# High halves of the second key operand moved by SBUF-to-SBUF transfers in a two-layer decoder

## The chip, the cores and the metric

The kernel runs on the eight cores of one Trainium2 chip. The sixteen sequences are split two to a core, and no core waits for another. The time is the device time of the slowest core in microseconds (us). PE is TensorE, PEld its weight loads, DVE is VectorE, ACT is ScalarE, POOL is GpSimd, SP is SyncE, which here only starts DMA transfers.

## The reference

Two decoder layers of width 128 on 256 positions; each is self-attention, cross-attention to a context of 1601 rows, and a feed-forward part, each followed by a layer norm. The part that matters here is the cross-attention of layer 0, with 16 heads of 64 dimensions:

```
q = (x @ Wq).reshape(B, N, 16, 64).transpose(0, 2, 1, 3)
k = (context @ Wk).reshape(B, M, 16, 64).transpose(0, 2, 1, 3)
v = (context @ Wv).reshape(B, M, 16, 64).transpose(0, 2, 1, 3)
sim = jnp.einsum('bhid,bhjd->bhij', q, k) * 64 ** -0.5
attn = jax.nn.softmax(sim, axis=-1)
out = jnp.einsum('bhij,bhjd->bhid', attn, v)
```

N is 256 and M is 1601.

## The kernel before

**Stages.** The program is a row of blocks: attention with rotary embedding (rope), the 64-dimension cross-attention (`wide_attention`), the second self-attention (chunked), the second cross-attention (cross), the experts. Only the code of `wide_attention` is changed.

**Pairs.** The wide stage handles the 16 heads two at a time. With two sequences that makes 16 pairs, numbered G = 8b + p (b the sequence, p the pair in it). This text calls them pair 0 to pair 15.

**Two key operands.** Keys and queries are held as fp16 high and low halves. `K1` (tile `keys`, four slots of pairs) has for each head of the pair the high half of its 64 dimensions on 64 partitions and the low half on the other 64. `K2` (tile `wide_whole`, two slots, `p % 2`) has the high half again on the same partitions, and on the others zeros and two rows of ones that add the row maxima. Its high halves are a copy of those in `K1`, on the same partitions: 64 partitions of 1601 fp16 numbers for each of the two heads. `copy_high` makes that copy on ACT, in four pieces of columns with two instructions each (L1501), eight instructions a pair. In the lists of units the pieces are called `C2`, four in each pair, and they are for the pair after.

**What a pair runs.** There are KT = 13 tiles of 128 keys (the last has 65). For tile t, `scoresT` does four matmuls into one of two banks (L1380 with `K1`, L1381 with `K2`), ACT takes the exponentials of all 512 columns (L1483), and `weigh` multiplies them by the values (L1393). `scoresT` of a tile waits until the exponentials of the tile two before are done, since it takes their bank. POOL adds up the exponentials (L1549), in the last two pairs together with DVE (L1641, L1644).

**Units beside the tiles.** The function `units(p, b)` gives a list, and `share` cuts it into 13 parts, one behind each tile, by the number of units alone. The same list is walked by PE, ACT and DVE. An "A" unit is a quarter of the scores of one head for the pair two further on (PE L1359, into one of two score banks) and its maximum over the columns by DVE (L1581); there are 16 of them a pair. "MT" turns the row maxima and adds them to the queries of the next pair. "FG" closes the pair before (PE L1406, then DVE L1606 and L1608). "K" makes a quarter of the keys of the pair three further on (PE L272, ACT L300 for the high half, DVE L324 for the low half), "Q" its queries, "V" a tile of the values. A unit that is in the list takes a place in `share` on every engine, also where that engine does nothing for it: a `C2` unit is work for ACT alone.

**Semaphores.** PE's first `scoresT` of a pair waits for `MT` of the pair before and for all four pieces of `K2` (`k2_ready`). ACT overwrites a slot of `K2` only when `scoresT` of the pair that had it is through (`t_full`). SP issues eleven weight loads at the head of the stage, and later the transfers that lay out the queries of the chunked stage.

## Time and profile before

| | |
|---|---|
| median of 3 runs | 889.03 us (887.49 to 889.76) |
| the profiled execution | 887.22 us |
| its span on the slowest core (core 1) | 885.4 us |
| spans of the eight cores | 882.5 to 885.4 us |
| busy over the span: PE, DVE, ACT, POOL | 84%, 73%, 62%, 46% |
| the wide stage: first `scoresT` to the last | about 151 to 508 us |

All times of rows are of core 1 in the profiled execution, in us from the start of its span. "Idle before" is time in which an engine did nothing just before an instruction, with the name of what ended it. PE's matmuls overlap, so PE counts as busy until the tail of a matmul has left; a wait of PEld (the weight load that must come first) shows a stall earlier and longer than the idle time of PE does. A pair's end is taken from the exponentials of its 65-row tile on ACT.

### The profile page before, as it was taken

To read this page: it belongs to the slowest core of one execution; us is meant where nothing else is said; L and a number is where in the kernel's file an instruction comes from. 1 tells how busy PE (TensorE), PEld (TensorE's weight loads), DVE (VectorE), ACT (ScalarE), POOL (GpSimd) and SP (SyncE) were. 2 spreads that over 40 slices of the span, in tenths; PEclk is the share of its full clock that TensorE was granted. 3 is DMA by queue.
4 is the path that set the end of the run, shared out by engine and by line. 5 is a ranking of instruction groups with operands and counts; after the bars stand their busy time and mean duration, and the time that the engine had idled before them with its cause. 6 is when DMAs were issued, how large, how long until landed. Compare 5 with 4: busy or idle time off the path is not lost. (4 is left out here: it accounts for less than half of the span.)

```text
span 885.4 us, 16135 instructions; the slowest of 8 cores (882.5 to 885.4 us)
## 1 busy us (share of the span) xinstructions
PE 745.4 (84%) x5660; PEld 360.5 (41%) x5660; DVE 643.6 (73%) x1349; ACT 546.1 (62%) x1030; POOL 410.4 (46%) x353
## 2 busy tenths in 40 slices
PE   2677875898889999999979965895899999998795
PEld 1333431344444555655535643442233333332342
DVE  2666867788887888788875747886887888981334
ACT  2244672477778788688758401590277777677694
POOL 4613430566666666666667724643022226300363
PEclk9989995899999999999999986897599999999798
DMA  6010102000000000000000001100010002100000
GB/s 178 21 33 6 29 1 73 1 1 1 1 1 1 1 1 1 1 1 1 1 1 1 15 2 37 25 2 12 1 34 29 28 28 60 37 1 1 1 1 12
DMA packets 17518, 15.14 MB, mean 17 GB/s; under 512 B 4596, under 2 KB 13558, under 8 KB 17438
## 3 DMA queue, kind: packets, MB, share of 16 engines
q1 hardware_dynamic: 14800, 11.65, 4.7%
q10 hardware_dynamic: 2638, 2.46, 1.0%
q8 instruction: 45, 0.74, 0.3%
q14 instruction: 35, 0.29, 0.1%
HBM read 12.27 MB, written 0.26 MB: 14 GB/s over the span
## 5 line engine op out<-in xcount | busy, mean ns | idle before, releaser
L1549 POOL TENSOR_TENSOR wide_acc<-wide_acc,exps 128x512 f32<-128x512 f32 (+1 forms) x164 | 209.4, 1277 | 91.9 <-ACT exps L1483 79.8
L1024 ACT ACTIVATE exps<-banks 128x512 f32<-128x512 f32 (+1 forms) x272 | 154.7, 603 | 108.8 <-PE banks L936 106.8
L1581 DVE TENSOR_REDUCE wide_mpart<-banks 128x1 f32<-128x400 f32 (+1 forms) x256 | 138.6, 572 | 49.1 <-PE banks L1359 37.4
L1483 ACT ACTIVATE exps<-banks 128x512 f32<-128x512 f32 (+1 forms) x208 | 122.2, 597 | 71.6 <-PE banks L1381 59.9
L1113 DVE TENSOR_REDUCE cross_mpart<-banks 128x1 f32<-128x400 f32 (+1 forms) x256 | 132.3, 568 | 31.7 <-PE banks L913 28.1
L1393 PE MATMUL banks<-exps,values 128*64 128x256 f32 (+1 forms) x832 | 111.4, 392 | 0.0
L1359 PE MATMUL banks<-keys,wide_Q 128*128 128x400 f16 (+1 forms) x256 | 85.6, 356 | 28.6 <-DVE wide_mpart L1581 20.9
L1380 PE MATMUL banks<-wide_Q,keys 128*128 128x256 f16 (+1 forms) x416 | 103.5, 276 | 3.5 <-ACT exps L1483 1.9
L1381 PE MATMUL banks<-wide_Q,wide_whole 128*128 128x256 f16 (+1 forms) x416 | 103.3, 276 | 0.0
L913 PE MATMUL banks<-keys,queries_apart 128*128 128x400 f16 (+1 forms) x256 | 84.6, 365 | 12.7 <-PEq L866 8.6
L936 PE MATMUL banks<-queries_apart,keys 128*128 128x512 f16 (+1 forms) x208 | 79.8, 391 | 5.7 <-DVEq L1138 2.8
L480 POOL TENSOR_TENSOR keys<-cross_raw,cross_hi 128x512 f16<-128x512 f32 (+1 forms) x32 | 30.2, 946 | 115.6 <-ACT cross_hi L473 115.2
L324 DVE TENSOR_TENSOR keys<-banks,keys 64x512 f16<-64x512 f32 (+1 forms) x128 | 73.4, 573 | 13.1 <-ACTq L301 9.6
L300 ACT ACTIVATE keys<-banks 64x512 f16<-64x512 f32 (+1 forms) x128 | 63.9, 499 | 27.1 <-PE banks L272 25.6
L1501 ACT ACTIVATE wide_whole<-keys 64x512 f16<-64x512 f16 (+1 forms) x128 | 68.7, 537 | 6.8 <-PEq L866 4.1
L949 PE MATMUL banks<-exps,values 128*32 128x256 f32 (+1 forms) x832 | 67.5, 397 | 0.0
L1393 PEld LDWEIGHTS banks<-exps,values 128*64 128x64 f32 (+1 forms) x832 | 51.4, 136 | 36.6 <-issue 19.1
L1359 PEld LDWEIGHTS banks<-keys,wide_Q 128*128 128x128 f16 x256 | 23.7, 98 | 82.8 <-DVE wide_mpart L1581 56.5
L281 PE MATMUL banks<-wide_wv_parts,contextT 128*128 128x512 f16 (+1 forms) x156 | 44.2, 395 | 10.0 <-DVEq L1150 3.3
L1380 PEld LDWEIGHTS banks<-wide_Q,keys 128*128 128x128 f16 (+1 forms) x416 | 41.5, 100 | 25.4 <-ACT exps L1483 6.9
L913 PEld LDWEIGHTS banks<-keys,queries_apart 128*128 128x128 f16 x256 | 22.9, 99 | 70.5 <-DVE cross_mpart L1113 48.3
L1381 PEld LDWEIGHTS banks<-wide_Q,wide_whole 128*128 128x128 f16 (+1 forms) x416 | 41.5, 100 | 15.6 <-issue 0.5
(232 smaller groups left out, 1163.4 us busy)
## 6 DMA issues: line engine op xcount, KB each, us to landing
moe_whole<-in_moe_w SPq DMA_DIRECT2D x16, 256.0 KB, 3.2
wide_whole<-in_ctx ACTq DMA_DIRECT2D x1, 768.0 KB
wide_whole<-in_ctx SPq DMA_DIRECT2D x1, 768.0 KB
wide_whole<-in_wide_wk ACTq DMA_DIRECT2D x1, 512.0 KB, 5.9
wide_whole<-in_wide_wv ACTq DMA_DIRECT2D x1, 512.0 KB, 8.4
queries_apart<-room SPq DMA_DIRECT2D x32, 16.0 KB, 1.8
room<-in_wide_wq SPq DMA_DIRECT2D x1, 512.0 KB, 4.1
wide_wo<-in_wide_wo SPq DMA_DIRECT2D x1, 512.0 KB, 4.1
```

The lines of the kernel that those rows point to most:

```text
L324: nc.vector.tensor_tensor(K1[o, u[1] % 4, i, a:z], M(b, u)[r, 0:z - a], K1[r, u[1] % 4, i, a:z], ALU.subtract)
L913: last = nc.tensor.matmul(out[:, 0:z - a], QZ[:, par, 4 * g + j, t * 128:t * 128 + 128], KO[:, par, g, a:z], start=True, stop=True, skip_g ...
L936: nc.tensor.matmul(psB[0:kn[kt], i], KO[:, par, g, kt * 128:kt * 128 + kn[kt]], QZ[:, par, 4 * g + 2 * i:4 * g + 2 * i + 2, :], start=True ...
L1024: nc.scalar.activation(P[0:kn[kt], (g * STEPS + s) % 8].rearrange("p j q -> p (j q)"), psB[0:kn[kt], s % 2], ACT.Exp, scale=SCALE).then_in ...
L1113: nc.vector.tensor_reduce(mpart[:, t, j, part:part + 1], k.ps[:, score_banks[ch % AB], 0:cuts[part + 1] - cuts[part]], AX.X, ALU.max).then ...
L1359: nc.tensor.matmul(k.ps[:, SCORE_BANKS[ch % AB], 0:z - a], Q1[:, p % 4, i, t * 128:t * 128 + 128], K1[:, p % 4, i, a:z], start=True, stop= ...
L1380: nc.tensor.matmul(out, K1[:, p % 4, i, ks], Q1[:, p % 4, i, :], start=True, stop=False, skip_group_check=True)
L1381: last = nc.tensor.matmul(out, K2[:, p % 2, i, ks], Q2[:, p % 4, i, :], start=False, stop=True, skip_group_check=True)
L1393: last = nc.tensor.matmul(psO[i * DQ:(i + 1) * DQ, 0:S], V[0:kn[t], t, (2 * p + i) * DQ:(2 * p + i + 1) * DQ], P[0:kn[t], (p * KT + t) % 8 ...
L1483: nc.scalar.activation(P[0:kn[t], (p * KT + t) % 8].rearrange("k i q -> k (i q)"), psB[0:kn[t], (p * KT + t) % 2], ACT.Exp, scale=SCALE).t ...
L1549: nc.gpsimd.tensor_tensor(out[0:kn[t]], out[0:kn[t]], exps_of(p, t)[0:kn[t]], ALU.add).then_inc(p_summed, 1)
L1581: nc.vector.tensor_reduce(mpart[:, t, 1 - i, part:part + 1], k.ps[:, SCORE_BANKS[ch % AB], 0:cuts[part + 1] - cuts[part]], AX.X, ALU.max). ...
```

## The change

ACT no longer copies. SP starts two transfers a pair, one for each head, from `K1` to `K2`, each 64 partitions of 1601 fp16 numbers. Those of pairs 0 and 1 stand at the head of SP's list, the others behind the weight loads, ahead of the transfers for the chunked queries. Each waits for the keys' high halves and for `scoresT` of the pair that had the slot. `k2_ready` becomes two semaphores, one a slot. The units `C2` are gone from the lists, so a list is four shorter and `share` cuts it elsewhere, on all engines.

```diff
     NK, DQ, NP, HB = NKC, 64, 8, 2
-    KT, kn, kcuts = CKT, CKN, CCUTS
+    KT, kn = CKT, CKN
...
         if not (last and p == 7):
             u[2:2] = [("MT", p)]
-            for i in range(4):
-                u[3 + 3 * i:3 + 3 * i] = [("C2", p, i)]
...
             def _(sp):
+                def copy_high(G):
+
+                    b, p = G // NP, G % NP
+                    sp.wait_ge(made.hi_ready, b * 32 + p * 4 + 4)
+                    if G < 2:
+                        sp.wait_ge(k2_set, G + 1)
+                    if due((G - 1) * KT):
+                        sp.wait_ge(t_full, (G - 1) * KT)
+                    for i in range(HB):
+                        r = slice(i * DQ, (i + 1) * DQ)
+                        sp.dma_start(K2[r, p % 2, i, :], K1[r, p % 4, i, :]).then_inc(k2_ready[p % 2], 16)
+
+                for G in range(2):
+                    copy_high(G)
                 for t, src in loads:
                     sp.dma_start(t[:], src).then_inc(w_ld, 16)
                 later.load(sp)
+                for G in range(2, NB * NP):
+                    copy_high(G)
                 for g in range(later.groups):
                     later.spread(sp, 0, g)
...
-                        pe.wait_ge(k2_ready, G * 4 + 4)
+                        pe.wait_ge(k2_ready[p % 2], (G // 2 + 1) * 32)
...
-                    a, z = kcuts[c], kcuts[c + 1]
-                    for i in range(HB):
-                        r = slice(i * DQ, (i + 1) * DQ)
-                        last = nc.scalar.activation(K2[r, p % 2, i, a:z], K1[r, p % 4, i, a:z], ACT.Copy)
-                    last.then_inc(k2_ready, 1)
...
-                for c in range(4):
-                    copy_high(0, 0, c)
-
```

ACT in pair 1, from behind the first piece of new keys to the last full tile. `exps<-banks` are the exponentials, `keys<-banks` the high halves of new keys, `wide_whole<-keys` the copies into `K2`. Before:

```order
L1483 ACTIVATE exps<-banks 128x512 x2
L1501 ACTIVATE wide_whole<-keys 64x512 x2
L1483 ACTIVATE exps<-banks 128x512 x3
L300 ACTIVATE keys<-banks 64x512 x2
L1483 ACTIVATE exps<-banks 128x512
L1501 ACTIVATE wide_whole<-keys 64x512 x2
L1483 ACTIVATE exps<-banks 128x512
L300 ACTIVATE keys<-banks 64x512 x2
L1483 ACTIVATE exps<-banks 128x512
L300 ACTIVATE keys<-banks 64x65 x2
L1483 ACTIVATE exps<-banks 128x512 x2
L1501 ACTIVATE wide_whole<-keys 64x512 x2
```

The same stretch now:

```order
L1499 ACTIVATE exps<-banks 128x512 x5
L300 ACTIVATE keys<-banks 64x512 x2
L1499 ACTIVATE exps<-banks 128x512 x2
L300 ACTIVATE keys<-banks 64x512 x2
L1499 ACTIVATE exps<-banks 128x512 x2
L300 ACTIVATE keys<-banks 64x65 x2
```

The copies are gone, and the last two pieces of new keys stand two exponentials apart where they stood one apart.

DVE in pair 1, from the queries' low halves (`wide_Q<-banks,wide_Q`) to the maxima's end. `wide_mpart<-banks` are the maxima of score quarters, `keys<-banks,keys` the low halves of new keys, `wide_Q<-banks` the turned row maxima, `wide_rsum` and `queries_apart` the end of the pair before. Before:

```order
L1581 TENSOR_REDUCE wide_mpart<-banks 128x1
L324 TENSOR_TENSOR keys<-banks,keys 64x512 x2
L1581 TENSOR_REDUCE wide_mpart<-banks 128x1
L1599 COPY wide_Q<-banks 64x256 x2
L1581 TENSOR_REDUCE wide_mpart<-banks 128x1 x3
L1606 RECIPROCAL wide_rsum<-banks 128x256
L1608 TENSOR_TENSOR queries_apart<-wide_oT,wide_rsum 128x256
...
L324 TENSOR_TENSOR keys<-banks,keys 64x512 x2
L1581 TENSOR_REDUCE wide_mpart<-banks 128x1
L324 TENSOR_TENSOR keys<-banks,keys 64x65 x2
L1581 TENSOR_REDUCE wide_mpart<-banks 128x1 x4
L1585 TENSOR_REDUCE wide_mfull<-wide_mpart 128x4
```

Now:

```order
L1580 TENSOR_REDUCE wide_mpart<-banks 128x1 x2
L324 TENSOR_TENSOR keys<-banks,keys 64x512 x2
L1580 TENSOR_REDUCE wide_mpart<-banks 128x1 x2
L1598 COPY wide_Q<-banks 64x256 x2
L1580 TENSOR_REDUCE wide_mpart<-banks 128x1 x2
L1605 RECIPROCAL wide_rsum<-banks 128x256
L1607 TENSOR_TENSOR queries_apart<-wide_oT,wide_rsum 128x256
...
L324 TENSOR_TENSOR keys<-banks,keys 64x512 x2
L1580 TENSOR_REDUCE wide_mpart<-banks 128x1 x2
L324 TENSOR_TENSOR keys<-banks,keys 64x65 x2
L1580 TENSOR_REDUCE wide_mpart<-banks 128x1 x2
L1584 TENSOR_REDUCE wide_mfull<-wide_mpart 128x4
```

The maxima stand in twos between the other work, where single ones and runs of three and four stood. The same happens in pairs 2 to 4. In pairs 6 to 11 the sequence of DVE is the same as before, and the units only stand behind other tiles.

## Rows read from the trace of the kernel before

**Rows 1.** Busy time by stretch: one pair each (1, 7, 14, 15)

```profile
core 1: us, PE busy (x) PEld busy (x) DVE busy (x) ACT busy (x) POOL busy (x), PEclk, DMA share, GB/s
...
178.50:200.50 22.00, 19.83 (x141) 10.81 (x140) 18.59 (x36) 16.33 (x31) 14.95 (x13) 1.00 0.00 1
...
314.50:336.90 22.40, 21.81 (x153) 12.03 (x152) 19.58 (x36) 18.68 (x37) 15.16 (x13) 1.00 0.01 1
...
474.40:491.40 17.00, 15.64 (x192) 8.97 (x195) 10.34 (x15) 11.97 (x23) 9.29 (x8) 1.00 0.00 1
491.40:507.80 16.40, 16.40 (x268) 10.13 (x260) 13.97 (x12) 7.88 (x15) 13.85 (x8) 1.00 0.10 19
```

**Rows 2.** Groups by line, 151 to 508 us: count, busy us, mean ns, idle before

```profile
L1581 DVE TENSOR_REDUCE wide_mpart<-banks 128x1 f32<-128x400 f32 x240 | 130.2, 572 | 47.8 <-PE banks L1359 37.0 <-DVE wide_MX L1591 0.3
L1483 ACT ACTIVATE exps<-banks 128x512 f32<-128x512 f32 (+1 forms) x208 | 122.2, 597 | 71.6 <-PE banks L1381 59.9 <-issue 5.7 <-POOL wide_acc L1549 2.3
...
L1501 ACT ACTIVATE wide_whole<-keys 64x512 f16<-64x512 f16 (+1 forms) x120 | 64.4, 537 | 2.6
```

**Rows 3.** Waits of PE, 151 to 508 us: total, times, longest

```profile
PE banks L1359 <- DVE wide_mpart L1581: 19.5, 34, 1.8
PE banks L1380 <- ACT exps L1483: 1.9, 6, 0.6
...
PE banks L1406 <- POOL wide_acc L1549: 0.7, 2, 0.4
```

**Rows 4.** Waits of PE's weight loads, 151 to 508 us

```profile
PEld banks L1359 <- DVE wide_mpart L1581: 49.2, 87, 2.0
...
PEld banks L1380 <- ACT exps L1483: 6.9, 16, 0.9
...
PEld banks L1393 <- ACT exps L1483: 1.3, 6, 0.2
...
PEld banks L1359 <- ACT values L304: 0.6, 1, 0.6
```

**Rows 5.** Timeline in pair 14: start, length, engine, line, idle before

```profile
481.27 1.27 ACT L1501 ACTIVATE wide_whole<-keys 64x512 f16<-64x512 f16 x2
...
482.56 1.09 ACT L1483 ACTIVATE exps<-banks 128x512 f32<-128x512 f32 x2
...
483.22 0.28 PE L1380 MATMUL banks<-wide_Q,keys 128*128 128x256 f16 x1 [0.61 <-ACT exps L1483]
...
485.62 0.28 PE L1380 MATMUL banks<-wide_Q,keys 128*128 128x256 f16 x1 [0.24 <-ACT exps L1483]
```

**Rows 6.** Waits of weight loads for ACT in pair 14, then in pair 15

```profile
PEld banks L1380 <- ACT exps L1483: 2.1, 4, 0.9
...
PEld banks L1380 <- ACT exps L1483: 2.3, 6, 0.4
```

**Rows 7.** Timeline of ACT at the head of the stage

```profile
139.12 4.41 ACT L1501 ACTIVATE wide_whole<-keys 64x512 f16<-64x512 f16 x8 [4.09 <-PEq L866]
152.18 0.60 ACT L1483 ACTIVATE exps<-banks 128x512 f32<-128x512 f32 x1 [8.64 <-PE banks L1381]
```

**Rows 8.** DMA issues: KB each, median us from issue to landing

```profile
queries_apart<-room SPq DMA_DIRECT2D x8, 64.0 KB, 2.1
...
room<-in_rope_wq SPq DMA_DIRECT2D x1, 256.0 KB, 7.0
```

**Rows 9.** Waits of PE for maxima in pair 1, then in pair 2

```profile
PE banks L1359 <- DVE wide_mpart L1581: 1.5, 3, 0.9
...
PE banks L1359 <- DVE wide_mpart L1581: 2.4, 4, 1.2
```

**Rows 10.** The page's GB/s line: traffic in 40 equal slices of the span

```profile
GB/s 178 21 33 6 29 1 73 1 1 1 1 1 1 1 1 1 1 1 1 1 1 1 15 2 37 25 2 12 1 34 29 28 28 60 37 1 1 1 1 12
```

**Rows 11.** Row of DVE maxima in the cross stage, 560 to 700 us

```profile
L1113 DVE TENSOR_REDUCE cross_mpart<-banks 128x1 f32<-128x400 f32 x121 | 62.0, 568 | 17.9 <-PE banks L913 16.3
```

More of the change, by code:

```diff
@@ L329, in wide_context @@
     made.load, made.load_next, made.load_weights = load, load_next, load_weights
-    made.K1, made.V, made.whole, made.wl_ready = K1, V, whole, wl_ready
+    made.K1, made.V, made.whole, made.wl_ready, made.hi_ready = K1, V, whole, wl_ready, hi_ready
     return made
@@ L412, in wide_operands @@
     made.K1, made.K2, made.Q1, made.Q2, made.V, made.k2_set, made.set_queries = context.K1, K2, Q1, Q2, context.V, k2_set, set_queries
+    made.hi_ready = context.hi_ready
     return made
@@ L1233, in wide_attention @@
     besides = {5: others[:1], 6: others[1:3], 7: others[3:5]}
-    NO_BANK = ("EN", "FN", "A", "C2")
+    NO_BANK = ("EN", "FN", "A")
     def units(p, b):
@@ L1334, in wide_attention @@
         p_summed, d_summed = sem("exps_summed"), sem("exps_summed_by_vector")
-        mx_ready, ot_ready, k2_ready = sem("max_ready"), sem("oT_ready"), sem("k2_ready")
+        mx_ready, ot_ready = sem("max_ready"), sem("oT_ready")
+        k2_ready = [sem(f"k2_ready{i}") for i in range(2)]
         x1_ready, x2_ready, ve_ready, rstd_ready = sem("x1_ready"), sem("x2_ready"), sem("var_ready"), sem("rstd_ready")
@@ L1491, in copy_out @@
                     nc.scalar.activation(oT[:], psO[:, 0:S], ACT.Copy).then_inc(ot_ready, 1)
-                def copy_high(G, p, c):
-                    if due((G - 1) * KT):
-                        act.wait_ge(t_full, (G - 1) * KT)
-                    if G < 2 and c == 0:
-                        act.wait_ge(k2_set, G + 1)
-                    a, z = kcuts[c], kcuts[c + 1]
-                    for i in range(HB):
-                        r = slice(i * DQ, (i + 1) * DQ)
-                        last = nc.scalar.activation(K2[r, p % 2, i, a:z], K1[r, p % 4, i, a:z], ACT.Copy)
-                    last.then_inc(k2_ready, 1)
                 def unit(b, u):
@@ L1523, in body @@
                             for u in share(us, t):
-                                if u[0] == "C2":
-                                    copy_high(b * 8 + p + 1, (p + 1) % 8, u[2])
-                                else:
-                                    unit(b, u)
+                                unit(b, u)
                 over_batches(body)
@@ L1654, in unit @@
                         end(b, b - 1, b * 8 + p - 1, (p - 1) % 8, u)
-                    elif u[0] not in ("C2", "FT"):
+                    elif u[0] != "FT":
                         made.dve(dve, b, u)
```

## The prediction

> **What bounds the kernel now.** I first read busy time by stretch, cut at the pairs of the wide stage [rows 1]. The TensorE clock is granted in full from pair 1 on, and the stage falls into three parts. In pair 1, and in the three alike behind it, PE is busy 19.8 of 22.0 us and DVE 18.6: the two run nearly level, with ACT at 16.3. In pairs 6 to 11, where tiles of values are made too, PE is busy 21.8 of 22.4 us (the row of pair 7), so it is all but full. At the end, in pair 14, all engines have slack. ACT is nowhere the fullest engine. The copies that go are 8 before and 120 inside the stretch from 151 to 508 us; those 120 are 64.4 us of ACT [rows 2]. They cannot be worth that much: the stage can only shrink by time in which PE stood still.
>
> So I next read who ended PE's idle time [rows 3]. Over the whole stretch of 357 us it is 19.5 us in 34 places for DVE's maxima, 1.9 us in 6 places for ACT's exponentials and 0.7 us in 2 places for POOL's sums. The same view for the weight loads [rows 4] gives an upper end, as a load may stand while the last matmul still streams: 49.2 us for the maxima, 6.9 us for the exponentials ahead of `scoresT`, 1.3 us ahead of `weigh`, 0.6 us for ACT's copy of a values tile. From the other side, ACT itself waited 59.9 us for PE ahead of its exponentials, and DVE 37.0 us [rows 2]. The picture is of a PE that is the bound, held up by DVE at times and by ACT seldom.
>
> **Part 1, the copies off ACT.** They lie beside PE's work except where an exponential comes late. That is plain in pair 14 [rows 5]: two copies of 1.27 us together end at 482.54, the exponentials follow at 482.56, and `scoresT`, which needs the first of them, starts at 483.22 after PE has been idle for 0.61 us. The next such place is 2.40 us later, with 0.24 us. Two exponentials and a piece of copies are 1.09 + 1.27 = 2.36 us of ACT, just the beat of 2.40 us, so ACT sets the pace there. In pair 14 the loads waited 2.1 us in 4 places [rows 6]; the idle time of PE in it is about half of that. In pair 15 there are no copies, and the loads still waited 2.3 us for exponentials [rows 6], in places of at most 0.4 us. These stay. So of the 6.9 us at `scoresT` no more than 6.9 - 2.3 = 4.6 us can go. The six places ahead of `weigh`, 1.3 us, are 0.2 us each, what PE needs there anyway; I leave them out. With the values tile's 0.6 us the upper end is 5.2 us; the lower end is the idle time of PE, 1.9 us. At 483.22 PE lost somewhat more than its idle time, because its last matmul's tail was still counted as busy. Half-way between the ends is 3.55 us; I take 3.2 us, a little below, since most of the 16 stalls of the loads left PE no idle time at all. What is late next is DVE in pairs 6 to 13, and PE itself in pair 14.
>
> The 8 copies ahead of pair 0 cost nothing now: they run from 139.12 to 143.53 and the first exponential comes at 152.18, released by PE [rows 7]. Nothing is gained by taking them away.
>
> **Part 2, the transfers.** Each is 64 x 1601 x 2 bytes = 205 KB, and two a pair, 32 in all. They need to land before the first `scoresT` of their pair. Their slot is free, and they start, when `scoresT` of the pair two before is through, so they have a whole pair: some 22 us in most pairs, and 17 us at the least, in pair 14 [rows 1]. No row has a transfer from SBUF to SBUF of this size. The nearest are 2.1 us for 64 KB within SBUF and 7.0 us for 256 KB in the crowd of loads at the start [rows 8]. I bound two transfers between 2.1 and 14 us, twice the slowest of these; even 14 us is covered. For pair 0 the cover is shorter: SP starts its list with the block, ACT's first copy at 139.12 marks that time, and `scoresT` comes about 12 us later, just before the exponential of 152.18 [rows 7]. 4 to 6 us, what the rows suggest for two, is covered there; at 14 us it would cost 2 us. So the transfers add 0, with 0 to 2 us as bounds. If the cover were gone altogether, each pair would pay some 5 us. Behind the first four transfers on SP stand the eleven weight loads, which are used 60 us and more later; behind the last stand the transfers of the chunked queries, which wait for units late in pair 14, and the copy for pair 15 is started at the beginning of that pair. Neither moves.
>
> In the Trainium skill, SBUF — State Buffer, section "Door 1: The DMA port swizzle", a transfer on 64 partitions reaches only as many ports as one on 32, half of the 16, and section "The DMA setup-cost knee" adds a fixed cost of roughly 2 us; my estimate from that page is 2 + 205 / 218 = 2.9 us for one. This speaks against cutting the copy by heads, but by that rule too the pair's copies would land within 6 us, and the sum would be the same.
>
> **Part 3, the lists.** Without `C2` a list has 23 units where it had 27 (pairs 1 to 4), 27 for 31 (pairs 6 to 11). PE and DVE did nothing for `C2`, so for them the place of all other units shifts against the tiles. In pairs 1 to 4 DVE's maxima come in twos between other work, and the last run before the row maxima is two where it was four. PE has two banks for scores: it runs ahead by two quarters and then waits for DVE. An even spacing lowers that wait. In pairs 1 and 2 PE lost 1.5 and 2.4 us to it [rows 9], and pairs 3 and 4 are like them, out of the 19.5 us [rows 3]; DVE has only 22.0 - 18.6 = 3.4 us of slack a pair [rows 1], so most of the wait stays. I take 0.4 us a pair, 1.6 us in all. In pairs 6 to 11 the order is the same, but the quarters of scores stand two behind some tiles where there was one and a `C2`; no change, to within a few tenths of a us each. In pair 14 "FG" comes two tiles later, so that POOL's sum is ready and its share of the 0.7 us [rows 3] goes; 0.3 us. The bounds: at best half of DVE's 19.5 us goes, 10 us; at worst 11 us are added, by the mechanism of the slower rival below.
>
> **The sum.** 3.2 + 0 + 1.6 + 0.3 = 5.1 us less. The profiled execution took 887.22 us, its span 885.4 us, and 1.8 us lie around it, which stays. That gives 882.1 us for such an execution. The median of the runs is 1.8 us above it, so the forecast for the median is 889.03 - 5.1 = 883.9, rounded to **884.0 us**, 0.57% less. A measurement of this kernel can tell some 0.3% from no change, which is 2.7 us.
>
> **The rivals.**
>
> *DVE takes over all of it (no change).* The places where ACT was late are next to places where DVE is late, and where DVE's maxima end PE's wait a little after ACT did, only the name of the wait changes. For it: waits for DVE are seven times those for ACT in the weight loads' view, 49.2 to 6.9 us [rows 4]. Against it: pair 14 takes no maxima of its own, and the 2 us there are ACT's alone. It would give about 1 to 2 us less, 887.5 us. Chance 0.26.
>
> *The spacing helps a lot.* If the even spacing takes half of DVE's 19.5 us [rows 3], the sum is 3.2 + 10 = 13 us, 876 us. For it speaks that the two engines in pairs 1 to 4 both have slack, so the wait is one of order, not of capacity; against it that nothing changes in order in pairs 6 to 11 and that pair 0, which has many of the waits, keeps its runs of three. Chance 0.07.
>
> *Slower: score quarters in twos behind a tile.* Where `C2` stood, the cut by count now puts two A units behind one tile: twice in each of pairs 6 to 11 (tiles 5 and 10), and once or so in each of the other pairs up to 13, some 20 places. If DVE is in a block of other work then, PE waits for a maximum of 0.57 us [rows 2] before it can go on to `scoresT`, and the exponentials behind that come late. That is 20 x 0.57 = 11.4 us at worst, less the 3.5 us of ACT and POOL: 8 us more, 897 us. It outweighs the gain from 3.5 / 20 = 0.18 us a place, and shows as slower by 0.3% from (3.5 + 2.7) / 20 = 0.31 us a place. Against it: DVE waited 37.0 us for PE ahead of maxima [rows 2], so it is often free, and each doubled A is one fewer behind some other tile. Chance 0.07.
>
> *The transfers slow the engines.* 32 x 205 KB = 6.6 MB cross SBUF while PE, ACT and DVE read it. In the cross stage, at 28 to 60 GB/s [rows 10], a maximum of 400 columns took 568 ns, against 572 ns at 1 GB/s in the wide stage [rows 2, 11]. The new load is 410 KB in 22 us, 19 GB/s. So this costs nothing that can be seen. If every PE, ACT and DVE instruction in the 5 us of each transfer were 5% slower, it would be 16 x 0.25 = 4 us, and the result 888. Chance 0.03. By the Trainium skill, SBUF — State Buffer, section "SBUF: two separate sides", engines and DMA have ports of their own and cannot slow each other; the two durations agree with it.
>
> *The copy does not come off the path, or lands late.* Chance 0.01.
>
> **How the numbers follow.** The forecast, 3 to 9 us less, has 0.56. With 0.26 for no change, 0.07 for much less, 0.07 for slower by order, 0.03 for the transfers and 0.01 for the rest they make 1. Faster by over 0.3% is the forecast and the large gain, 0.63 less a margin for its lower edge, 0.60. Slower by over 0.3% is most of the slower cases, 0.08. The rest, 0.32, is within 0.3%. The range of 8 in 10 must take in the no-change case up to its upper half and the bounds of the parts: 889 - 11 = 878 at the low end; at the high end 889 + 1.5 = 890.5.
>
> **What would show it.** In the profile after, ACT's busy time falls by the copies' time, about 69 us with the 8 at the head, and PE's does not change. The waits of weight loads for exponentials fall to about those of pair 15; the stretch of pair 14 shortens by 1 to 2 us. First `scoresT` stays where it is, and no wait of PE names a transfer. Transfers land in 2 to 6 us. PE's wait for maxima in pairs 1 to 4 falls slightly; if it rises, part 3 was wrong in sign. The prediction is wrong if the stage from the first `scoresT` to the last shortens by less than 2 or more than 10 us, or if time moves outside of the wide stage.

## The result and the profile after

The changed kernel takes 884.64 us (median of 6 runs), the kernel before 888.72 us in the 6 runs that stand beside it. The ratio is 0.9958, with a 95% interval of 0.9940 to 0.9976: 3.7 us less, between 2.1 and 5.3. One of the six executions of each kernel was some per cent longer, with a lower granted clock on one die; such executions stand in the medians and not in the ratios, and the one experiment whose profiled execution was of this kind is read on core 6, of the other die. The profiled execution took 885.08 us, its span on the slowest core (core 0) 883.3 us.

Busy time by stretch, one pair each as in [rows 1] (pairs 1, 7, 14, 15):

```profile
core 0: us, PE busy (x) PEld busy (x) DVE busy (x) ACT busy (x) POOL busy (x), PEclk, DMA share, GB/s
178.70:201.20 22.50, 19.78 (x141) 10.71 (x140) 18.71 (x34) 12.63 (x24) 13.63 (x11) 1.00 0.08 19
313.40:335.50 22.10, 21.84 (x154) 12.08 (x153) 18.89 (x36) 14.72 (x29) 15.29 (x13) 1.00 0.08 20
472.60:487.90 15.30, 15.16 (x184) 9.47 (x188) 11.70 (x17) 7.56 (x15) 9.03 (x7) 1.00 0.11 28
487.90:504.10 16.20, 16.20 (x245) 9.93 (x244) 13.17 (x11) 7.71 (x14) 12.66 (x9) 1.00 0.09 19
```

ACT is 3.7 to 4.4 us less busy in each of the first three stretches. PE's busy time has hardly moved; pair 14 has gone from 17.0 to 15.3 us, pair 15 from 16.4 to 16.2, pair 7 from 22.4 to 22.1. Pair 1 has become longer, 22.0 to 22.5 us.

Groups by line from 151 to 505 us, the answers to two rows of [rows 2]:

```profile
L1580 DVE TENSOR_REDUCE wide_mpart<-banks 128x1 f32<-128x400 f32 x240 | 129.7, 571 | 46.2 <-PE banks L1375 35.8 <-issue 0.5
L1499 ACT ACTIVATE exps<-banks 128x512 f32<-128x512 f32 (+1 forms) x208 | 122.3, 597 | 117.9 <-PE banks L1397 109.6 <-issue 5.5 <-POOL wide_acc L1548 1.1
```

ACT waits 109.6 us for PE ahead of its exponentials where it waited 59.9: of the 64.4 us freed in this stretch, 49.7 have become this one wait. Single instructions keep their length: 571 ns for a maximum, 597 ns for an exponential.

Waits of PE over the same stretch, the answer to [rows 3]:

```profile
PE banks L1375 <- DVE wide_mpart L1580: 21.5, 37, 1.5
PE banks L1383 <- DVE wide_MX L1590: 1.5, 1, 1.5
PE banks L1396 <- DVEq L1599: 0.7, 1, 0.7
```

and of its weight loads, the answer to [rows 4]:

```profile
PEld banks L1375 <- DVE wide_mpart L1580: 48.5, 80, 1.9
...
PEld banks L1396 <- ACT exps L1499: 3.5, 9, 0.4
...
PEld banks L1409 <- ACT exps L1499: 2.1, 10, 0.2
```

PE no longer stands idle for an exponential at all (1.9 us before). The loads wait 3.5 us for them where they waited 6.9, and the longest such wait is 0.4 us, not 0.9. DVE's share is as it was. In pair 14, the stretch of [rows 5], the timeline after reads (start, length, engine, line, idle before):

```profile
478.75 1.09 ACT L1499 ACTIVATE exps<-banks 128x512 f32<-128x512 f32 x2 [1.34 <-PE banks L1397]
...
480.10 0.28 PE L1396 MATMUL banks<-wide_Q,keys 128*128 128x256 f16 x1
...
480.74 1.16 ACT L1499 ACTIVATE exps<-banks 128x512 f32<-128x512 f32 x2 [0.91 <-PE banks L1397]
...
482.20 0.28 PE L1396 MATMUL banks<-wide_Q,keys 128*128 128x256 f16 x1
```

Here ACT waits for PE, about 1 us each time, and PE's `scoresT` of two tiles comes every 2.10 us, where it came every 2.40 us with ACT setting the pace.

The transfers, in the view of DMA issues, with the issues on SP at the head of the stage:

```profile
wide_whole<-keys SPq DMA_DIRECT2D x32, 200.1 KB, 3.1
```

```profile
140.38 2.52 SPq L1351 DMA_DIRECT2D wide_whole<-keys  x4
142.95 0.59 SPq L1356 DMA_DIRECT2D wide_wo<-in_wide_wo  x1
```

A transfer of 205 KB lands 3.1 us after its issue. The first four are issued by 142.90 us, and the first exponential on this core starts at 153.41.

**A ruler that is finer than the total.** The total varies by some 3 us from run to run, mostly by when the wide stage begins. The time within the stage varies less. I take the stage from the first exponential of pair 0 to the start of the 65-row exponential of pair 15, and the end of a pair from its own 65-row exponential. For pair 14 before, from ACT's timeline of [rows 7] carried on:

```profile
474.34 0.59 ACT L1483 ACTIVATE exps<-banks 65x512 f32<-65x512 f32 x1
491.28 0.59 ACT L1483 ACTIVATE exps<-banks 65x512 f32<-65x512 f32 x1 [1.64 <-PE banks L1381]
```

491.28 - 474.34 = 16.94 us. Read in this way on core 0, in us, each kernel's one profiled execution:

| kernel | stage | pair 0 | 1 | 2 | 3 | 4 | 5 | 6 | 7 | 8 | 12 | 13 | 14 | 15 |
|---|---|---|---|---|---|---|---|---|---|---|---|---|---|---|
| before | 354.6 | 25.5 | 22.0 | 22.3 | 22.2 | 22.0 | 25.6 | 21.9 | 22.4 | 22.2 | 23.8 | 20.8 | 16.9 | 16.2 |
| changed | 350.7 | 25.3 | 22.6 | 22.0 | 22.0 | 22.0 | 23.9 | 22.3 | 22.1 | 22.0 | 24.3 | 20.3 | 15.3 | 16.2 |

On cores 0, 3 and 6 the stage reads 354.5 to 354.8 before and 350.3 to 350.7 after, and over all eight cores 354.5 to 355.3 and 350.3 to 350.8, so it can tell some 0.5 us. In these two kernels only pair 0 differs between cores by more than 0.2 us; in one experiment it does so by 1.6 us. Pairs 1 to 15 alone are 329.1 to 329.3 us before and 325.4 to 325.5 us after, on every core. The stage accounts for the whole: 3.9 us here, 3.7 us in the total. It comes from pair 5 (1.7), pair 14 (1.6), pair 13 (0.5), and smaller gains, less 0.4 to 0.6 us each that pairs 1, 6 and 12 lose.

**The granted clock in the ruler.** In pairs 1 to 15 of both kernels the granted TensorE clock is 1.00 on all cores, the full level of 2.4 GHz, so the gain there owes nothing to it. In pair 0 it is partly at the other level, 1.2 GHz, in both (0.87 before and 0.85 after, as means over the pair on core 0). In several experiments it also falls inside a later pair, on some cores and not on others. Here is pair 2 of one program, the lists of the change with ACT's copies (second experiment below), on core 0 and then on core 1:

```profile
200.90:226.10 25.20, 21.45 (x140) 11.40 (x140) 19.42 (x36) 16.86 (x33) 15.19 (x13) 0.93 0.01 1
...
201.60:225.20 23.60, 19.86 (x141) 10.75 (x140) 19.45 (x36) 16.76 (x33) 15.23 (x13) 1.00 0.00 1
```

PEclk is 0.93 and 1.00, and the pair takes 25.2 and 23.6 us. On both cores PE had stood still for 1.23 us at the head of this pair; on core 0 the clock fell just after, on core 1 it did not. Over the experiments a pair with one such fall is 0.9 to 1.7 us longer than the same pair of the same program without it. A time of a pair can be compared only together with its clock.

### The profile page after: what moved, and what is told of

Its sections match the earlier page's. It is cut to its first block and busy times, and to the rows that moved or that the text cites. A ratio compares the mean times of both kernels' runs of the same rounds, so it can differ in the third digit from the quotient of the medians.

```text
span 883.3 us, 16055 instructions; the slowest of 8 cores (878.7 to 883.3 us)
## 1 busy us (share of the span) xinstructions
PE 744.2 (84%) x5660; PEld 362.0 (41%) x5660; DVE 643.2 (73%) x1349; ACT 479.8 (54%) x902; POOL 410.3 (46%) x353
## 5 line engine op out<-in xcount | busy, mean ns | idle before, releaser
L1499 ACT ACTIVATE exps<-banks 128x512 f32<-128x512 f32 (+1 forms) x208 | 122.3, 597 | 117.9 <-PE banks L1397 109.6
L1375 PE MATMUL banks<-keys,wide_Q 128*128 128x400 f16 (+1 forms) x256 | 85.1, 356 | 31.2 <-DVE wide_mpart L1580 22.9
L1375 PEld LDWEIGHTS banks<-keys,wide_Q 128*128 128x128 f16 x256 | 23.6, 98 | 84.8 <-DVE wide_mpart L1580 55.8
L914 PEld LDWEIGHTS banks<-keys,queries_apart 128*128 128x128 f16 x256 | 22.9, 99 | 71.0 <-DVE cross_mpart L1114 48.4
L304 ACT ACTIVATE values<-banks 128x512 f32<-128x512 f32 (+1 forms) x52 | 30.8, 595 | 28.9 <-PE banks L281 28.6
```

Of the source, the lines that this page charges most:

```text
L914: last = nc.tensor.matmul(out[:, 0:z - a], QZ[:, par, 4 * g + j, t * 128:t * 128 + 128], KO[:, par, g, a:z], start=True, stop=True, skip_g ...
L1375: nc.tensor.matmul(k.ps[:, SCORE_BANKS[ch % AB], 0:z - a], Q1[:, p % 4, i, t * 128:t * 128 + 128], K1[:, p % 4, i, a:z], start=True, stop= ...
L1499: nc.scalar.activation(P[0:kn[t], (p * KT + t) % 8].rearrange("k i q -> k (i q)"), psB[0:kn[t], (p * KT + t) % 2], ACT.Exp, scale=SCALE).t ...
```

## Experiments

The theory of the prediction is that ACT's late exponentials bring two thirds and the new lists one third. Its rivals are that one of the two brings it all, that the transfers cost something, and, as it turned out, that the load on ACT never mattered and only its place did.

**Transfers, with the lists of before.** The changed kernel with the empty `C2` kept in the lists:

```diff
             u[2:2] = [("MT", p)]
+            for i in range(4):
+                u[3 + 3 * i:3 + 3 * i] = [("C2", p, i)]
```

> SP's transfers as in the changed kernel, but the empty units C2 stay in the lists, so that PE and DVE keep the order of before and only ACT is relieved. Theory A (ACT's late exponentials are two thirds of the gain, the lists one third): the stage from its first to its last exponential, 354.5 to 355.3 us before and 350.4 to 350.7 after, is 352 us here; pair 14 is shorter by 1.6 us as in the changed kernel, pairs 0 and 5 are as before. Theory B (the lists bring nearly all): 354 us, with only pair 14 shorter. Theory C (the relief of ACT brings all): 350.5 us.

Measured: ratio 0.9959 (0.9944 to 0.9974), stage 350.8 us on core 0 (349.7 and 351.2 on two others, all of it from pair 0). Pair 14 is 15.2 us, pair 5 is 24.9, pairs 7 and 8 are 22.0 and 22.1. So relieving ACT with PE's and DVE's order untouched already gives the whole gain, theory C, though not pair by pair: of pair 5's 1.7 us it gives 0.7.

**Lists of the change, copies on ACT.** The kernel before, with `C2` out of the lists and ACT's four copies of a pair behind the same tiles as before. These are tiles 3, 7, 11 and 12 in pairs 1 to 4; in pairs 6 to 11 they are 2, 5, 7 and 10, in pair 13 they are 5, 7, 8 and 10, and in pair 14 they are 4, 6, 8 and 9.

```diff
-            for i in range(4):
+            for i in range(4 if copies else 0):
                 u[3 + 3 * i:3 + 3 * i] = [("C2", p, i)]
...
                             for u in share(us, t):
+                                unit(b, u)
+                            for u in share(units(p, b, copies=True), t):
                                 if u[0] == "C2":
                                     copy_high(b * 8 + p + 1, (p + 1) % 8, u[2])
-                                else:
-                                    unit(b, u)
```

> The lists of the changed kernel for PE, DVE and ACT, but ACT makes the copies as before, behind the same tiles as before. Theory A: the stage is 353 us, pair 14 is as long as before (16.9 us) and pairs 0 and 5 are as short as after. Theory B: 351 us. Theory C: 354.5 us. If the two parts add up, the stage's gains here and in the run with the old lists sum to the 4.1 us of the whole change.

Measured: ratio 1.0077 (1.0058 to 1.0097), stage 362.5 us on core 0 and 360.5 to 363.8 us over the eight. No theory had this. Pairs 1 to 4 take 23.8, 25.2, 23.4 and 24.9 us where they took about 22. Part of it is a wait that nobody priced. The end of pair 2 in this run, around PE's first `scoresT` of pair 3:

```profile
226.06 0.59 ACT L1483 ACTIVATE exps<-banks 65x512 f32<-65x512 f32 x1
226.29 1.06 DVE L1581 TENSOR_REDUCE wide_mpart<-banks 128x1 f32<-128x400 f32 x2
226.68 0.53 ACT L1501 ACTIVATE wide_whole<-keys 64x65 f16<-64x65 f16 x2
...
227.30 0.27 PE L1380 MATMUL banks<-wide_Q,keys 128*128 128x256 f16 x1 [1.22 <-issue]
```

The last piece of the copy ends at 227.21 and PE starts at 227.30, after 1.22 us: it waited for `k2_ready`. In the stage that sums up to this (waits of PE):

```profile
PE banks L1359 <- DVE wide_mpart L1581: 21.9, 36, 1.5
PE banks L1380 <- issue: 5.4, 5, 1.2
PE banks L1380 <- ACT exps L1483: 1.5, 5, 0.5
```

5.4 us "issue" against 0.8 us before; each of the five waits ends 0.1 us behind the last piece of a copy. That is 4.6 us more, of 7.9 us that the stage grew. Most of the rest is the clock: pairs 2 and 4 are those with a fall on this core, some 1.5 us each against cores without one (25.2 to 23.6 and 24.9 to 23.4). So the new lists with ACT's copies cost some 5 us by their waits, and some 3 more by the clock that such waits can bring down. The two parts of the change do not add up: +7.9 for the lists alone, -3.8 for the transfers alone, -3.9 for both.

**No transfers from pair 2 on.** This kernel leaves out the high halves of pairs 2 to 15, so its output is not the reference's.

```diff
-                for G in range(2, NB * NP):
-                    copy_high(G)
...
-                        pe.wait_ge(k2_ready[p % 2], (G // 2 + 1) * 32)
+                        pe.wait_ge(k2_ready[p % 2], 32)
```

> The changed kernel without the transfers of pairs 2 to 15: the second key operand keeps the high halves of pairs 0 and 1, so the output is not the reference's. It shows what the transfers cost beside the other work. If they are hidden and slow nobody, the stage is 350.6 us as after, within 0.3 us. If they slow the engines or the tiles, it is shorter by 1 us or more.

Measured: ratio 0.9956 (0.9941 to 0.9971), stage 350.6 us, and every pair within 0.1 us of the changed kernel's.

**Transfers twice.**

```diff
+                    for again in range(2 if G >= 2 else 1):
+                        if again:
+                            sp.wait_ge(k2_ready[p % 2], 32 + (G // 2 - 1) * 64 + 32)
                         for i in range(HB):
...
-                        pe.wait_ge(k2_ready[p % 2], (G // 2 + 1) * 32)
+                        pe.wait_ge(k2_ready[p % 2], 32 + (G // 2) * 64)
```

> Each pair from 2 on makes its two transfers twice, the second time when the first two have landed; PE waits for all four. If the transfers are hidden and cost nothing beside other work, the stage is 350.6 us as after: four transfers take some 9 us and the shortest cover is a pair of 15.3 us. If each transfer slows the engines, the stage grows by as much as it shrinks in the run without them.

Measured: ratio 0.9969 (0.9947 to 0.9991), stage 350.7 us, pairs within 0.1 us again. The page's traffic line shows the doubled load (its slices 9 to 22 are in the wide stage), first in this run, then in the one without transfers:

```profile
GB/s 179 11 41 6 30 1 110 1 38 38 39 39 38 39 38 38 39 38 38 38 39 39 14 3 36 25 2 12 1 34 29 29 28 64 34 1 1 1 1 12
```

```profile
GB/s 179 12 41 6 30 1 110 1 1 1 1 1 1 1 1 1 2 1 1 1 1 1 14 1 37 25 2 12 1 34 29 28 28 61 37 1 1 1 1 12
```

From 1 through 19 to 38 GB/s the stage on core 0 does not move by 0.2 us. The transfers cost nothing and slow nobody.

**Transfers late.** SP starts them when twelve of the thirteen tiles of the pair before are scored:

```diff
-                    if due((G - 1) * KT):
-                        sp.wait_ge(t_full, (G - 1) * KT)
+                    if G >= 2:
+                        sp.wait_ge(t_full, (G - 1) * KT + KT - 1)
```

> From pair 2 on SP starts the transfers only when twelve of the thirteen tiles of the pair before are scored, so most of the cover is gone. A transfer lands 3.1 us after its issue and the second is issued some 0.6 us later; a tile is about 1.7 us. If a late transfer stands on PE's path in full, each of 14 pairs grows by 2 to 3 us, the stage to 380 to 390 us, and PE waits for the DMA ahead of its first scores. If other work takes the place (only the order of waits changes), it grows by less than 10 us.

Measured: 894.59 us in one execution, stage 362.0 to 363.5 us on cores 0, 3 and 6, pairs 2 to 15 longer by 0.1 to 1.3 us and mostly by 0.9. (On core 2 pair 12 has a fall of the clock and grows by 2.8 us, to a stage of 364.0 us.) That is 11 to 13 us, between the two expectations: a late transfer does stand on the path, yet PE's wait is short, as the waits of PE on core 3 show.

```profile
PE banks L1375 <- DVE wide_mpart L1580: 19.4, 33, 1.5
PE banks L1396 <- issue: 12.3, 13, 1.3
PE banks L1375 <- DMA wide_whole<-keys: 1.5, 1, 1.5
```

That is one wait in each of the 14 pairs, 13.8 us in all, 0.99 us a pair. How much cover was left, the head of pair 2 shows:

```profile
198.96 1.09 SPq L1351 DMA_DIRECT2D wide_whole<-keys  x2
...
202.80 0.27 PE L1396 MATMUL banks<-wide_Q,keys 128*128 128x256 f16 x1 [0.81 <-issue]
```

From the first issue to PE's start it is 3.84 us, of which PE was idle for 0.81. The other 3.0 us are the last tile and the quarters of scores behind it, more cover than I had counted. The cover in the changed kernel is a whole pair.

**ACT's copies for one pair.** The transfers with the old lists, but the copies for pair 15 by ACT, during pair 14, behind the tiles of before. SP leaves out the transfers of pair 15, and PE waits for ACT's four pieces in their place; the diff shows ACT's part alone.

```diff
                             for u in share(us, t):
-                                unit(b, u)
+                                if u[0] == "C2" and (b, p) == (1, 6):
+                                    copy_high(15, 7, u[2])
+                                else:
+                                    unit(b, u)
```

> Transfers with the old lists (stage 349.7 to 351.2 us, pair 14 at 15.2 us), but the copies for pair 15 are made by ACT again, during pair 14, behind the tiles of before. If pair 14's 1.7 us are the work of its own eight copies, pair 14 is 16.9 us and all others are as in the run with the old lists. If they come from elsewhere, such as POOL or the pair before, pair 14 stays at 15.2 us.

Measured: 883.60 us in one execution; pair 14 is 16.7 us, where it is 15.2 us without these copies, and pairs 1 to 13 are unchanged within 0.1 us. The 0.47 and 0.24 us idle places are back, as the timeline shows:

```profile
477.85 0.28 PE L1398 MATMUL banks<-wide_Q,keys 128*128 128x256 f16 x1 [0.47 <-ACT exps L1501]
...
478.31 1.27 ACT L1516 ACTIVATE wide_whole<-keys 64x512 f16<-64x512 f16 x2
...
479.61 1.08 ACT L1501 ACTIVATE exps<-banks 128x512 f32<-128x512 f32 x2
...
480.26 0.28 PE L1398 MATMUL banks<-wide_Q,keys 128*128 128x256 f16 x1 [0.24 <-ACT exps L1501]
```

So 1.5 us of pair 14's gain is shown to be the work of its own copies. The 0.25 us that are still gained are about the 0.27 us for which PE waited in pair 14 for POOL's sum before, and for which it waits 0.14 us here.

**ACT's copies behind earlier tiles,** 2, 5, 8 and 9, first with the lists of the change, then with those of before:

```diff
-                                if u[0] == "C2":
-                                    copy_high(b * 8 + p + 1, (p + 1) % 8, u[2])
-                                else:
-                                    unit(b, u)
+                                unit(b, u)
+                            if t in (2, 5, 8, 9) and not (b == NB - 1 and p == NP - 1):
+                                copy_high(b * 8 + p + 1, (p + 1) % 8, (2, 5, 8, 9).index(t))
```

> As the run with ACT's copies and the new lists (362.5 to 363.8 us, pairs 1 to 4 at 23.4 to 25.2 us), but the four pieces stand behind tiles 2, 5, 8 and 9, not 3, 7, 11 and 12. If the 8 us lost there came from the last pieces holding PE's first scoresT of the next pair, pairs 1 to 4 are back to 22 us and the stage is 352 to 355 us. If they came from ACT's load beside the new order of keys and maxima, the stage stays at 360 us or more.

> The kernel before with one edit: ACT makes its copies behind tiles 2, 5, 8 and 9 of a pair. No transfers, and the lists keep their empty places. If the place of the copies was what cost time and not their 69 us of ACT, the stage is 351 to 352 us and the kernel is within 0.15% of the changed one. If ACT's load counts, it is 353.5 to 354.8 us, as before.

Measured: with the new lists 884.67 us in one execution, stage 351.5 to 352.8 us, pairs 1 to 4 at 23.0, 21.9, 21.4 and 21.7 us. The 1.3 us between cores are pair 12: 24.6 us at full clock on two cores, 25.6 to 25.9 us with a fall on the other six. With the old lists ratio 1.0031 (1.0019 to 1.0042), stage 358.3 us and pairs 1 to 4 at 22.9, 22.6, 22.4 and 22.3 us. So the same 120 copies, on the same engine, make a stage of anything from 351.5 to 363.8 us, depending on where they and the units beside them stand, and on the clock (the lowest and highest stage of the cores):

| high halves copied by | lists of before | lists of the change |
|---|---|---|
| ACT, tiles of before (3, 7, 11, 12 in pairs 1 to 4) | 354.5 to 355.3 | 360.5 to 363.8 |
| ACT, tiles 2, 5, 8, 9 in every pair | 358.3 to 358.6 | 351.5 to 352.8 |
| transfers | 349.7 to 351.3 | 350.3 to 350.8 |

The run with the new lists settles its question for the last piece: moved away from the pair's end, the 8 us go, the waits at `k2_ready` and the falls of the clock in pairs 2 to 4 with them. The run with the old lists failed its expectation the other way: I thought that early was good in itself, and it costs 3.5 to 3.7 us. The place of this loss is pair 13, 24.8 us where it was 20.8; pairs 1 to 4 and 12 lose 2.5 us together, and pairs 0 and 5 give 2.6 back. Its weight loads wait longer for exponentials, 12.5 us on core 6 against 6.9 us before, and POOL's sum comes late once:

```profile
PEld banks L1359 <- DVE wide_mpart L1580: 46.7, 87, 2.5
PEld banks L1380 <- ACT exps L1483: 12.5, 25, 0.9
```

```profile
PE banks L1406 <- POOL wide_acc L1548: 2.8, 2, 2.1
```

The 2.1 us stand at the head of pair 13, where PE had waited 0.4 us for that sum before. Pair 13 on core 6, here and then in the kernel before:

```profile
450.80:475.60 24.80, 20.43 (x130) 10.70 (x129) 14.08 (x28) 12.69 (x23) 15.38 (x13) 0.86 0.01 1
...
452.90:473.70 20.80, 17.62 (x130) 9.66 (x129) 12.99 (x28) 13.11 (x26) 14.64 (x12) 1.00 0.01 2
```

ACT has no more to do in it; PE has the same 130 matmuls, 2.8 us longer, at a clock of 0.86 against 1.00. So the late sum and the two falls of the clock in this pair, the first as PE's 2.1 us of waiting end, make up most of the 4 us. Why POOL is late there I did not follow. In pairs 1 to 4 of those lists pieces of new keys, 1.2 us of ACT each, stand behind tiles 8 and 9 too, so copy, keys and exponential meet in one tile. That this costs the 1.7 us of these four pairs is likely and not shown: with the new lists, where pairs 1 to 4 lose nothing together, a copy and a piece of keys also share tiles 2 and 9. What makes one place good stays open to that extent.

**A better version, and what ACT's free time is worth.** First each pair gets the list that was shorter for it: `C2` places are kept except in pairs 5 and 13.

```diff
             u[2:2] = [("MT", p)]
+            for i in range(4 if (b, p) not in ((0, 5), (1, 5)) else 0):
+                u[3 + 3 * i:3 + 3 * i] = [("C2", p, i)]
```

> Transfers as in the changed kernel. The empty C2 places are kept in the lists of all pairs but 5 and 13, where the lists of the changed kernel were shorter in time (23.9 against 24.9 us and 20.3 against 20.7). If each pair's time belongs to its own list, the stage is 350.8 - 1.0 - 0.4 = 349.4 us, and the kernel is about 1.3 us faster than the changed one. If a pair's gain is given back by the next (the changed lists lose 0.6 us in pairs 1, 6 and 0.5 in 12), it is 350.7 us.

Measured: ratio 0.9934 (0.9918 to 0.9949), stage 350.2, 349.7 and 349.6 us. Pair 5 is 23.5, pair 13 is 20.4, but pair 6 is 22.3 where the old list had it at 21.6: it pays for its neighbour. In pairs 1 to 15 the kernel takes 324.0 us, against 325.0 with the old lists and 325.4 with the new ones: 1.0 of the 1.4 us that own lists were to bring. The whole stage is 0.5 to 1.0 us better than the change on these cores; the intervals of the totals overlap.

Then, on top of it, ACT takes a copy from DVE, the second one of the queries' high halves:

```diff
             for i in range(HB):
                 r = slice(i * DQ, (i + 1) * DQ)
+                o = slice((1 - i) * DQ, (2 - i) * DQ)
                 nc.scalar.activation(Q1[r, u[1] % 4, i, :], M(b, u)[r, 0:S], ACT.Copy)
+                nc.scalar.activation(Q1[o, u[1] % 4, i, :], M(b, u)[r, 0:S], ACT.Copy)
...
-                nc.vector.tensor_copy(Q1[o, p % 4, i, :], Q1[r, p % 4, i, :])
```

> As the hybrid lists, and ACT, not DVE, also makes the second copy of the queries' high halves (52 instructions in all, DVE about 0.3 us each, ACT 0.38 us each from PSUM). Theory 1: DVE is what PE waits for now, and the freed ACT can take work off it: of 15.6 us of DVE a fifth to a half shows, the stage is 342 to 346.5 us. Theory 2: DVE's lateness comes from the order alone, and ACT's extra work falls where PE's first scores of the pair wait for the queries: 349 to 350 us, no gain.

Measured: ratio 0.9915 (0.9902 to 0.9928), stage 345.7 us on all three cores. By its ratio it is the best kernel here, 7.6 us below the kernel before, though its interval overlaps that of the hybrid lists. The expectation had the count and the length of DVE's copies wrong and their sum right, as a row of the kernel before over the stage shows (count, busy us, mean ns):

```profile
L407 DVE COPY wide_Q<-wide_Q 64x256 f16<-64x256 f16 x26 | 15.6, 601 | 0.4
```

The stage's 4 us lie in theory 1's range. 1.4 us of them are in pairs 1 to 15, at full clock in both, and some 2.6 us in pair 0. Pair 0 on core 0, with the hybrid lists alone and then with the queries' copy on ACT:

```profile
153.20:179.50 26.30, 21.82 (x121) 10.27 (x119) 18.73 (x38) 7.92 (x14) 13.79 (x11) 0.85 0.00 1
...
150.20:173.40 23.20, 19.98 (x121) 9.69 (x119) 16.83 (x36) 8.57 (x17) 13.80 (x11) 0.93 0.00 1
```

With the hybrid lists alone PE stood still for 2.0 us in one place for a maximum, and its clock fell a second time just behind it; now no such wait in pair 0 is over 0.5 us, and the second fall is gone, so the 2.6 us are DVE's relief and the clock together. The total gained less than the stage beside the hybrid lists alone, some 1.6 us of 4; the blocks behind the stage took some back on part of the cores, which I did not follow up.

Two controls, to see if this needs the transfers. The same kernel with ACT's early copies in place of the transfers:

> As the hybrid lists with the queries' second high halves on ACT (345.7 us), but with ACT's early copies in place of the transfers. If ACT has room for both, the stage is 346 to 347 us and the transfers are not needed. If the copies use up the room that the queries' work needs, it is 349 us or more: then the transfers are worth their place only together with more work on ACT.

and the kernel before with nothing but the queries' copy moved to ACT:

> The kernel before with one edit: ACT, not DVE, makes the second copy of the queries' high halves. ACT's own copies stay where they were. If DVE's relief is worth 4 us by itself (349.7 to 345.7 us with the transfers), the stage is 350.5 us here. If it needs ACT's free time, it is 353 us or more.

Measured: ratio 1.0011 (1.0003 to 1.0020), stage 354.5 us for the first; 0.9991 (0.9982 to 1.0000), stage 351.8 to 353.1 us for the second. The second lies between its two expectations, with 2 us of its gain in pair 0 and pairs 8 to 11 up to 0.5 us longer than before; its 353.1 us belong to two cores where the clock falls in pair 12 (25.2 us against 23.7 on the other six). Pair 0 gains its 2 us or more with the transfers and without them. In pairs 1 to 15, at full clock, ACT's added work is worth 1.4 us when the copies are gone (324.0 to 322.6) and 0.6 us when they are not (329.2 to 328.6). So DVE's relief brings most of the 4 us by itself, and what it needs ACT's free time for is about 0.8 us. The first shows again how a bad place costs: 8.8 us between transfers and early copies, of which pairs 1 to 4 have 2.4, pairs 9 to 11 1.8, pair 14 1.5 and pair 12 2.1, the last with a clock of 0.93 on every core. It does not tell how much of that is ACT's load, since its copies stand behind the tiles that did badly with nearly the same lists.

## Why the prediction was right or wrong

The forecast was 884.0 us, 5.1 us less; measured were 884.64 us and 3.7 us less, inside the range. The path, the late exponentials and the hidden transfers, was right; the lists were not, and that the sum came so near is in part luck. Step by step:

**What bounds.** Right. PE is the bound, held up by DVE; 64.4 us less of ACT brought 3.9 us. ACT's waits for PE grew by 49.7 us.

**Part 1, copies off ACT, 3.2 us.** Right in mechanism, too small: 3.8 us with the old lists on core 0, and 4.2 us in pairs 1 to 15 alone (329.2 to 325.0), where the clock is full in both. The bounds of 1.9 and 5.2 us held. Pair 14 gave 1.6 to 1.7 us, 1.5 of them shown by putting the copies back. What I did not have is pair 5 (0.7 us) and pairs 2, 3, 4, 6 and 7 (0.2 to 0.4 each), where PE was idle for ACT 0.2 to 0.5 us a pair or not at all. PE's idle time for exponentials fell by 1.9 us in all, half of the gain, so that view was, as said, a lower end. The weight loads' view, which fell from 6.9 to 3.5 us, was the nearer one.

**Part 2, the transfers, 0 us.** Right, and shown three ways: none, one set and two sets of them give the same stage within 0.2 us on core 0. A transfer took 3.1 us. My estimate from the Trainium skill, SBUF — State Buffer, sections "Door 1: The DMA port swizzle" and "The DMA setup-cost knee", was 2.9 us, and the trace's 3.1 us is near it. The same page of the Trainium skill, section "SBUF: two separate sides", by which DMA and engines cannot slow each other, agrees as well: 572 ns for a maximum without transfers, 571 ns with them. The price without cover was given as some 5 us a pair. It entered no sum, and no run took all the cover away: with some 3.0 us of it left a pair paid 0.7 to 1.3 us, and 1.5 us in one. From the 3.84 us between issue and PE's start I would now estimate 3.8 us a pair without any.

**Part 3, the lists, 1.6 us less.** Wrong, in sign too. "An even spacing lowers that wait" is the step that failed. PE's waits for the maxima in pairs 1 to 4 together are 8.5 us before, 8.5 us with the transfers and the old lists, and 8.9 us in the changed kernel. Against the old lists with transfers, pair 1 is 0.6 us longer and pairs 2 to 4 are within 0.2 us. In pair 1 the waits rose from 1.5 to 2.6 us, in pair 2 they fell from 2.4 to 2.1. These are the rows of after that answer to [rows 9]:

```profile
PE banks L1375 <- DVE wide_mpart L1580: 2.6, 4, 1.2
...
PE banks L1375 <- DVE wide_mpart L1580: 2.1, 4, 0.9
```

Pairs 6 to 11, called unchanged, have pair 6 longer by 0.6 us and the others as they were. The real gain of the lists, 1.0 us in pair 5, I did not look for. There the old list puts "X" and "Q" behind one tile, and "Q" needs ACT's copy of what "X" made; the transfers alone leave that wait in place (pair 5 of the run with the old lists):

```profile
268.12 0.67 PE L366 MATMUL banks<-room 128*128 128x256 f32 x2 [0.79 <-issue]
```

The new list puts a tile between them, and the same matmul of the changed kernel starts without a wait, which is 0.8 of the 1.0 us:

```profile
270.06 1.52 PE L1409 MATMUL banks<-exps,values 128*64 128x256 f32 x12
271.51 0.70 PE L366 MATMUL banks<-room 128*128 128x256 f32 x2
```

All in all the lists changed the stage by -0.1 us on core 0, and that only through pair 0, which differs between cores; in pairs 1 to 15 they cost 0.4 us (325.0 to 325.4). The forecast was near because the first part was too small by 0.6 to 1.0 us and the third too large by 1.6 to 2.0.

**POOL in pair 14, 0.3 us.** PE's wait of 0.27 us is gone after the change, but not because "FG" comes later: it is gone with the old lists too, where pair 14 takes 15.2 us against 15.3. What is gained there comes with ACT's copies and not with the lists.

**The rivals.** DVE taking over all: refuted, though PE's idle time for maxima did rise, 19.5 to 21.5 us. Spacing helping a lot, and quarters in twos making it slower by 8 us: both refuted with transfers, where the lists cost 0.4 us. What the second feared, a list that costs 8 us, exists, but with copies on ACT and by another wait, at `k2_ready`, and the lower clock behind it. A fall of the clock was among none of the rivals; it plays no part between the two kernels of the forecast, whose pairs 1 to 15 run at 1.00. Transfers slowing the engines: refuted.

## What to carry to other kernels

A copy that sits in an engine's in-order queue can cost far more or less by its place than its length tells: here the same copies on ACT made a stage of 351.5 to 363.8 us, and the transfers a stage of 349.7 to 351.3 with the old list or the new one. So when work goes from an engine to a DMA queue, try also whether a better place on the engine gives most of it, and move the lists and the copies apart in the experiments, since their effects need not add up. The time set free on one engine invites work from the one that bounds, but measure that move without the freed time as well: of the 4 us that one copy taken over from DVE brought here, all but 0.8 us came without it. And before a longer stretch is put down to a wait, read the granted clock in it: here a fall inside one pair added 0.9 to 1.7 us to the wait that stood ahead of it.

## What I had not expected of the hardware

Transfers within SBUF of 205 KB on 64 partitions, 38 GB/s of them all through the stage, changed no pair by more than 0.1 us. And where the clock is full, the time of a pair repeats mostly within 0.2 us over the eight cores of a program while the total moves by 3 us, so that a single profiled execution, read by stages, told apart kernels whose totals overlap. Where it differs by 0.9 us or more, from pair 1 on, the granted clock differs too: waits of PE of 1.2 us were followed by a fall from 2.4 to 1.2 GHz on one core and by none on the next, in the same pair of the same program.
